# Latent attention and experts: two set-up stages taken into the phases that follow them

**Trace summary.** One profiled execution on the slowest core, in us unless ns is written; L12 is line 12 of the kernel. 1 busy time (PEld: TensorE's weight loads), 2 busy tenths in 40 slices (PEclk: granted clock), 3 DMA queues, 4 the chain that ended last, 5 costly groups with the idle time before them and its releaser, 6 DMA issues. The chain is left out here.

```text
span 2471.8 us, 49339 instructions
## 1 busy us (share of the span) xinstructions
PE 2068.9 (84%) x13983; PEld 1792.9 (73%) x13983; DVE 1678.2 (68%) x4186; ACT 1464.2 (59%) x3580; POOL 865.6 (35%) x1569
## 2 busy tenths in 40 slices
PE   3988989999988991489999997999999584598895
PEld 2777777777777771379899886889898472486774
DVE  3767667676766664568888874888888572243556
ACT  2776666676766661457877863787877431153431
POOL 2434233433434330025455430454445236302213
PEclk6999999999999995799999998999999656699997
DMA  3000000000000003500000000000000112134433
GB/s 115 1 18 19 18 31 22 14 22 15 20 18 22 15 9 111 170 1 0 0 0 0 0 0 0 0 0 0 0 0 0 58 64 98 63 104 127 150 101 111
DMA packets 66223, 93.71 MB, mean 38 GB/s; under 512 B 7712, under 2 KB 56736, under 8 KB 65952
## 3 DMA queue, kind: packets, MB, share of 16 engines
q1 hardware_dynamic: 59936, 75.40, 9.6%
q0 software_dynamic: 6144, 16.79, 2.2%
HBM read 50.22 MB, written 37.75 MB: 36 GB/s over the span
## 5 line engine op out<-in xcount | busy, mean ns | idle before, releaser
L379 POOL TENSOR_SCALAR wa_prob<-wa_prob,wa_rinv 128x192 f32<-128x192 f32 x512 | 242.1, 488 | 544.9 <-DVE wa_rinv L548 544.8
L1090 ACT CAST la_pThi<-la_b_t 128x512 fp32r<-128x512 f32 x512 | 294.3, 588 | 153.6 <-PE la_b_t L1311 141.6
L1150 DVE TENSOR_TENSOR la_pTlo<-la_b_t,la_pThi 128x512 fp32r<-128x512 f32 x512 | 342.3, 685 | 43.9 <-ACT la_pThi L1090 39.7
L1066 POOL TENSOR_SCALAR la_prob<-la_prob,la_rinv,la_level 128x1024 f32<-128x1024 f32 x256 | 304.6, 1200 | 80.3 <-DVE la_rinv L1192 80.3
L1183 DVE TENSOR_REDUCE la_nmax<-la_b_s 128x1 f32<-128x1024 f32 x256 | 311.4, 1218 | 23.3 <-PE la_b_s L1300 23.0
L1311 PE MATMUL la_b_t<-la_ident,la_prob 128*128 128x128 f32 x2048 | 302.6, 275 | 11.4 <-DVE la_pTlo L1150 6.2
L1103 ACT ACTIVATE la_prob<-la_b_s,la_nmax 128x1024 f32<-128x1024 f32 x256 | 288.2, 1126 | 9.0 <-DVE la_nmax L1183 9.0
L1311 PEld LDWEIGHTS la_b_t<-la_ident,la_prob 128*128 128x128 f32 x2048 | 236.5, 141 | 58.9 <-DVE la_pTlo L1150 42.4
L1320 PE MATMUL la_b_o<-la_pThi,la_v_st 128*128 128x256 f32 x1024 | 268.7, 297 | 0.0
L1320 PE MATMUL la_b_o<-la_pTlo,la_v_st 128*128 128x256 f32 x1024 | 253.0, 280 | 0.0
L439 ACT ACTIVATE wa_prob<-wa_prob,wa_nmax 128x192 f32<-128x192 f32 x512 | 229.4, 452 | 2.4 <-DVE wa_nmax L540 2.3
(11 more groups left out here) (300 smaller groups left out, 5572.2 us busy)
## 6 DMA issues: line engine op xcount, KB each, us to landing
x_sorted<-la_zeros SPq DMA_DIRECT2D x10, 1024.0 KB
ex_arena<-x_sorted SPq DMA_DIRECT2D x80, 128.0 KB
y_sorted<-ex_arena SPq DMA_DIRECT2D x80, 128.0 KB
ex_arena<-in_experts SPq DMA_DIRECT2D x9, 768.0 KB, 4.2
wa_xa<-in_x SPq DMA_DIRECT2D x8, 512.0 KB, 4.4
wa_v_st<-wa_v_st SPq DMA_DIRECT2D x16, 256.0 KB, 3.1
wa_xr<-in_x SPq DMA_DIRECT2D x8, 512.0 KB, 3.8
x_scratch<-wa_xr SPq DMA_DIRECT2D x8, 512.0 KB
```

What stands on the lines that cost most here:

```text
L379: x = nc.gpsimd.tensor_scalar(p, p, rinv[:, r, hd:hd + 1], 1.0, ALU.mult, ALU.mult)
L1066: nc.gpsimd.tensor_scalar(p, p, rinv[:, h:h + 1], level[:, h, j:j + 1], ALU.mult, ALU.mult).then_inc(S["pn"], 1)
L1090: nc.scalar.copy(pT[0][:, 4 * j:4 * j + 4, h % 2, :], b_t[j % 2][:].rearrange("p (k n) -> p k n", k=4)).then_inc(S["thi"], 1)
L1150: return nc.vector.tensor_tensor(out, psum, hi.bitcast(F32), ALU.subtract)
```

**Timings so far.**

| | before |
|---|---|
| median of 3 runs | 2465.14 us (2463.38 to 2468.73) |
| the profiled execution | 2473.52 us, span 2471.8 us |
| TensorE busy | 2068.9 us, 84% |
| VectorE busy | 1678.2 us, 68% |
| ScalarE busy | 1464.2 us, 59% |
| GpSimd busy | 865.6 us, 35% |
| windowed attention ends | 938 us |
| latent attention's first chunk, its last store | 1015 us, 1934 us |
| experts' first tile | 1960 us |

**Computes.**

```python
x = L0_attn_x                                   # (2, 2048, 256) f32
mod = (_silu(L0_c) @ L0_wmod).reshape(2, 6, 1, -1)
sa, ca, ga, sb, cb, gb = (mod[:, i] for i in range(6))
ga, gb = (sign(g) * max(abs(g), 0.25) for g in (ga, gb))
h = _layernorm(x) * (1 + ca) + sa
x = x + ga * attn(h)        # 16 heads of 64, causal window of 64, out @ Wo
h = _layernorm(x) * (1 + cb) + sb
x = x + gb * ffn(h)
# ffn(X): nx = rmsnorm(X, g1); 4 heads over one shared latent key and value (64 wide), all 2048 tokens
#         X = X + attn @ Wo.T; nx = rmsnorm(X, g2)
#         router over 8 experts, top 2; X + shared_swiglu(nx) + combined experts(nx)
```

**Modification.** The first phase's set-up makes all six modulation rows and both gates, and stores three rows in DRAM. The set-up block of the latent phase is gone: its loads come at the head of the phase, raw weights land in the prob buffer, and each chunk is normalised (VectorE), modulated (GpSimd) and squared (ScalarE) while the chunk ahead of it is projected; the batch and chunk loops are unrolled. ScalarE squares each finished tile in the attention loop for the experts' norm. The experts' set-up block is gone as well; its constants and small splits stand at the head of the phase's own block.

```diff
-                nc, sems, "wa0_", c2, A, (0, 1, 2), bc, (False, True, False))
+                nc, sems, "wa0_", c2, A, (0, 1, 2, 3, 4, 5), bc, (False, True, False, False, True, False))
...
+                sp.wait_ge(s_g2, 5)
+                sp.dma_start(A["rows"], bc[:, 3:6, :, :]).then_inc(s_rows, 16)
+                sp.wait_ge(s_rows, 16)
...
+                dve.wait_ge(s_g, 5)
+                floor_gate(nc, dve, bc[:, 5, :, :], gate_abs[:], s_g2)
...
-            load, mscalar, mtensor, mvector, (s_bc, n_bc) = modulation_rows(
-                nc, sems, "la0_", c2, A, (3, 4), bc, (False, True))
-            wload, wscalar, wvector = split_weights(nc, sems, "la0_w", [
-                ([(A["wq2"], rq[:])], rq[:], *flat4(wq)),
-                ([(A["wk2"], rk[:])], rk[:], *flat(wk)),
-                ([(A["wv2"], rv[:])], rv[:], *flat(wv)),
-                ([(A["wo2"], ro[0:64, :]), (A["wo2"], ro[64:P, :])], ro[:], *flat(wo))])
-            block = c2.enter_context(nc.Block())
...
-            def _(sp):
-                for g in range(NG):
-                    sp.dma_start(x2[:, g * CT:(g + 1) * CT, :], x1[:, g * CT:(g + 1) * CT, :]).then_inc(s_x, 16)
-                load(sp)
-                wload(sp)
-                sp.dma_start(g1[:], A["g1"].to_broadcast([P, D])).then_inc(s_g1, 16)
-                sp.wait_ge(s_g1, 16)
...
-                def squares(b, first):
-                    for k in range(4):
-                        act.wait_ge(s_h, first + k + 1)
-                        nc.scalar.activation(square[:], tile_at(first + k), ACT.Square,
-                                             accum_out=ms[:, bass.ds(first + k, 1)]).then_inc(s_sq, 1)
-                        act.wait_ge(s_sq, first + k + 1)
-                tiles(act, squares)
-                act.wait_ge(s_var, 2)
-                nc.scalar.activation(rrms[:], ms[:], ACT.Sqrt).then_inc(s_root, 1)
...
-                mvector(dve)
-                dve.wait_ge(s_x, 16 * NG)
-                for k in range(TT):
-                    nc.vector.bn_stats(stats[:, k, :], x2[:, k, :]).then_inc(s_bn, 1)
-                dve.wait_ge(s_bn, TT)
-                for k in range(TT):
-                    nc.vector.bn_aggr(mv[:, k, :], stats[:, k, :]).then_inc(s_ag, 1)
-                dve.wait_ge(s_ag, TT)
-                nc.vector.tensor_scalar(var[:], mv[:, :, 1], EPS_LN, None, ALU.add).then_inc(s_var, 1)
-                dve.wait_ge(s_root, 1)
-                nc.vector.reciprocal(rstd[:], rstd[:]).then_inc(s_rs, 1)
-                dve.wait_ge(s_rs, 1)
-                newton_rsqrt(nc, dve, rstd[:], var[:], newton[:], lambda k: dve.wait_ge(s_nwt, k), s_nwt)
-
-                def scale(b, first):
-                    for k in range(4):
-                        at = tile_at(first + k)
-                        nc.vector.scalar_tensor_tensor(out=at, in0=at, scalar=mv[:, bass.ds(first + k, 1), 0], in1=bc[:, 1, b, :],
-                                                       op0=ALU.subtract, op1=ALU.mult).then_inc(s_scaled, 1)
-                    for k in range(4):
-                        at = tile_at(first + k)
-                        dve.wait_ge(s_scaled, first + k + 1)
-                        dve.sem_inc(s_carrier, 1)
-                        nc.vector.scalar_tensor_tensor(out=at, in0=at, scalar=rstd[:, bass.ds(first + k, 1)], in1=bc[:, 0, b, :],
-                                                       op0=ALU.mult, op1=ALU.add).then_inc(s_h, 1)
-                tiles(dve, scale)
...
+        raw = [prob[:, 0, 0:1024], prob[:, 1, 0:256], prob[:, 1, 512:1024], prob[:, 2, 0:1024]]
+        parts = list(zip(raw, (flat4(wq), flat(wk), flat(wv), flat(wo))))
...
+            sp.dma_start(x2[:, 0:CT, :], x1[:, 0:CT, :]).then_inc(s_x[0], 16)
+            sp.dma_start(raw[0], A["wq2"]).then_inc(s_w[0], 16)
+            sp.dma_start(raw[1], A["wk2"]).then_inc(s_w[1], 16)
+            sp.dma_start(raw[2], A["wv2"]).then_inc(s_w[2], 16)
+            sp.dma_start(bc[:], A["rows"][:, 0:2, :, :]).then_inc(L["rows"], 16)
+            sp.dma_start(g1[:], A["g1"].to_broadcast([P, D])).then_inc(L["g1"], 16)
+            for half in range(2):
+                sp.dma_start(raw[3][DH * half:DH * half + DH, :], A["wo2"]).then_inc(s_w[3], 16)
+            for g in range(1, NG):
+                sp.dma_start(x2[:, g * CT:(g + 1) * CT, :], x1[:, g * CT:(g + 1) * CT, :]).then_inc(s_x[g], 16)
...
-            with eng.Fori(0, NB) as b:
+            for b in range(NB):
...
-                with eng.Fori(0, NC) as c:
+                for c in range(NC):
...
+            def modulate(g):
+                if g == 0:
+                    pool.wait_ge(L["rows"], 16)
+                for t in range(CT):
+                    at = of_tile(g, t)
+                    pool.wait_ge(L["xn"], g * CT + t + 1)
+                    nc.gpsimd.tensor_tensor(at, at, bc[:, 1, g // NC, :], ALU.mult).then_inc(L["hm"], 1)
+                    pool.wait_ge(L["hm"], g * CT + t + 1)
+                    nc.gpsimd.tensor_tensor(at, at, bc[:, 0, g // NC, :], ALU.add).then_inc(L["h"], 1)
+
+            def prep(need, b, c):
+                if b * NC + c + 1 < NG:
+                    modulate(b * NC + c + 1)
...
+            def root(g):
+                act.wait_ge(L["var"], g + 1)
+                nc.scalar.activation(rstd[:], var[:], ACT.Sqrt).then_inc(L["sd"], 1)
+
+            def squares(g):
+                for t in range(CT):
+                    act.wait_ge(L["h"], g * CT + t + 1)
+                    if g * CT + t:
+                        act.wait_ge(L["sq"], g * CT + t)
+                    nc.scalar.activation(square[:], of_tile(g, t), ACT.Square, accum_out=ms[:, t:t + 1]).then_inc(L["sq"], 1)
+
+            def root_mean(g):
+                act.wait_ge(L["ms"], g + 1)
+                nc.scalar.activation(rrms[:], ms[:], ACT.Sqrt).then_inc(L["sd2"], 1)
+
+            def begin():
+                for i, (src, (hi, lo)) in enumerate(parts):
+                    act.wait_ge(s_w[i], 16 if i < 3 else 32)
+                    nc.scalar.copy(hi, src).then_inc(L["wh"], 1)
+                root(0)
+                squares(0)
+                root_mean(0)
+
             def prep(need, b, c):
+                g = b * NC + c + 1
...
+                    if h == 0 and g < NG:
+                        root(g)
...
+                    if j == 1 and g < NG:
+                        squares(g)
...
+                if g < NG:
+                    root_mean(g)
...
+                if not first:
+                    residual_squares(need, b * NT + n - 1)
+
+            def residual_squares(need, n):
+
+                need("res", 0)
+                need("sqr", -1)
+                nc.scalar.activation(square[:], x2[:, bass.ds(n, 1), :].rearrange("p o d -> p (o d)"), ACT.Square,
+                                     accum_out=sum_squares[:, bass.ds(n, 1)]).then_inc(S["sqr"], 1)
...
+            def moments(g):
+                dve.wait_ge(s_x[g], 16)
+                for t in range(CT):
+                    nc.vector.bn_stats(stats[:, t, :], of_tile(g, t)).then_inc(L["bn"], 1)
+
+            def variances(g):
+                for t in range(CT):
+                    dve.wait_ge(L["bn"], g * CT + t + 1)
+                    nc.vector.bn_aggr(mv[:, t, :], stats[:, t, :]).then_inc(L["ag"], 1)
+                dve.wait_ge(L["ag"], g * CT + CT)
+                nc.vector.tensor_scalar(var[:], mv[:, :, 1], EPS_LN, None, ALU.add).then_inc(L["var"], 1)
+
+            def normalise(g):
+                dve.wait_ge(L["sd"], g + 1)
+                nc.vector.reciprocal(rstd[:], rstd[:]).then_inc(L["rs"], 1)
+                dve.wait_ge(L["rs"], g + 1)
+                newton_rsqrt(nc, dve, rstd[:], var[:], newton[:], lambda k: dve.wait_ge(L["nwt"], 3 * g + k), L["nwt"])
+                for t in range(CT):
+                    nc.vector.tensor_scalar(of_tile(g, t), of_tile(g, t), mv[:, t, 0:1], rstd[:, t:t + 1],
+                                            ALU.subtract, ALU.mult).then_inc(L["xn"], 1)
+
+            def mean_square(g):
+                dve.wait_ge(L["sq"], g * CT + CT)
+                nc.vector.tensor_scalar(ms[:], ms[:], 1.0 / D, EPS_RMS, ALU.mult, ALU.add).then_inc(L["ms"], 1)
+
             def tokens(g):
 
+                dve.wait_ge(L["sd2"], g + 1)
+                nc.vector.reciprocal(rrms[:], rrms[:]).then_inc(L["rs2"], 1)
+                dve.wait_ge(L["rs2"], g + 1)
+                newton_rsqrt(nc, dve, rrms[:], ms[:], newton2[:], lambda k: dve.wait_ge(L["nwt2"], 3 * g + k), L["nwt2"])
+                if g == 0:
+                    dve.wait_ge(L["g1"], 16)
                 for t in range(CT):
-                    at = x2[:, bass.ds(g * CT + t, 1), :].rearrange("p o d -> p (o d)")
-                    nc.vector.scalar_tensor_tensor(out=xa[:, t, :], in0=at, scalar=rrms[:, bass.ds(g * CT + t, 1)], in1=g1[:],
```

(101 more changed lines are left out.)

138 lines of the change are left out of this document (24 added, 114 removed).

**After the run.** The kernel needs nearly the same time, 0.27% more.

Before: 2468.39 us, median of 42 runs (2462.59 to 2476.42). After: 2475.54 us, median of 42 runs (2467.29 to 2480.34). The ratio is 1.0027, 95% interval 1.0021 to 1.0034: the change costs about 7 us, where 12 us less was forecast.

The account below looks back on a forecast made before the run. It took two set-ups with TensorE nearly idle (77 and 26 us) as the removable time, with part of the gain given back: 2465 - 46 - 14 + 10 + 29 + 9 = 2453 us, 8 times in 10 between 2432 and 2471 us.

Parts of the forecast that it names:

- Set-up before the latent attention: Between the first phase and the latent attention: first transposes some 32 us after the 77 us window opens, 46 us saved.
- Set-up before the experts: Before the experts: row set-up and 32 squares go, about 12 us of 26 stay, 14 us saved.
- First set-up: At the kernel's start: twelve modulation products instead of six, a second gate (2.8 us), three more loads (2 us); 10 us lost.
- The projection chunks: Latent attention's projection: transposes wait about 4.2 us longer for new tokens in six chunks; with the turn, 29 us lost.
- the turn into the first attention tiles: From projection chunks to attention tiles: a loss counted with six chunks of about 4.2 us in the 29 us.
- GpSimd's length: In each projection chunk's chain: eight GpSimd operations of 0.735 us and their waits, 7 us.
- The square in the attention tile: ScalarE in the 24 us attention tile: one more 0.61 us square against 0.27 us slack; 0.3 us for 30 tiles, 9 us.
- The forecast's other way: Tiles and chunks: square costs 20 us, chunks lose 6 us each (12 us more), 2476 us; slower by over 0.2%: 0.18.

**Why the prediction was wrong: the saved set-ups were spent in the projection chunks.**

**The main cause.** The two set-up stages gave back 41.9 and 12.8 us, 54.7 together, close to the 60 forecast. The eight projection chunks of the latent attention took 37.0 us of it again (60.8 to 85.5 us in the first batch, 62.2 to 74.5 in the second), the longer first set-up 12.7 us, and the attention tiles 4.8 us. That is 54.5 us, so the gain was spent again. In a chunk that prepares the next one, the squares, the mean squares, the root, its Newton steps and the four scaled tiles all run after TensorE's last product, and TensorE waits 5.60 us for them where it waited 1.18, six times; and after this wait its granted clock is 0.50, so that the products that follow are slow as well. The second chunk took 21.1 us and not 14.1.

**Set-up before the latent attention: right in kind, 4 us too much.** Forecast was 46 us saved; 41.9 were. Two things lengthen this stage. The root of the first chunk was placed behind four weight casts on ScalarE, and the last cast waited 4.46 us for its weights to land, and VectorE stood idle for 7.21 us until the root. And with the modulation on VectorE in place of GpSimd the stage was 2.4 us shorter. No run moved the root alone.

**Set-up before the experts: held.** 14 us forecast, 12.8 measured; 11.9 us remain of 24.7, for the landing, cast and remainder of the shared expert.

**First set-up: 10 us forecast, 12.7 measured.** The kernel before with this part alone added took 10.0 us longer (ratio 1.0043, 1.0027 to 1.0060), and its first moments came 12.5 us later, so this part is shown by itself. The six products cost 6.4 us, the second gate 2.8 us and the loads 3.5 us, where the forecast put 2 on the loads. This alone cancels the saving before the experts.

**The projection chunks: the step that failed.** The forecast was 4.2 us of waiting for each of six chunks and about as much for the turn into the first attention tiles, 29 us in all; 37.0 were measured. The wait itself was right: it grew by 4.4 us (1.18 to 5.60), 26.4 us for the six. What was put at nothing is the clock behind the wait. In the third chunk of the first batch, which lost 6.6 us (14.1 to 20.7), 4.4 us are waiting, 0.5 us lie between the first of eight transposes and the first product (the transposes alone went from 1.10 to 1.94 us), and 1.9 us on the first six pairs of products (2.88 to 4.76 us), which started 0.86 us apart for as long as the clock stood at its lower level of 1.2 GHz; the rest ran 0.2 us faster. With twenty further products filling the wait, this chunk kept its clock at 1.00 and took 18.2 us, though its chain hadn't changed, and the kernel took 0.5% less than the kernel before.

The clock cost this much only where the kernel before had kept it. Two chunks of the first batch lost 7.0 and 6.6 us. Two of the second batch, which in the kernel before had taken 16.8 and 16.9 us at a lowered clock, lost 3.6 and 3.5 us, less than the wait alone. The six lost 30.3 us together, so the longer waits leave 3.9 us, the clock above all. The turn into the first tiles took 6.0 us more and the time ahead of the first remainders 0.6. Of the 8.0 us by which the 37.0 exceed the forecast, the clock is thus about half, and the turn some 2. The last chunk of the second batch prepares nothing and took 14.1 us for 14.0.

**Why the chain stood so late.** It wasn't GpSimd's length, which the forecast had in the chain with 7 us: with the modulation on VectorE the tiles were ready 2.6 us before the first square and the chunk still took 20.7 to 21.0 us. A part is ScalarE's order. The squares stood behind its wait for the last v product, though the last tile from GpSimd was all but ready; put ahead of that wait, they ended 1.2 us earlier counted from the first v copy, and the chunks took 19.0 to 20.1 us. The other part is VectorE's room. With the whole chain a chunk ahead, and nothing of it left before the last v copy, TensorE still waited 2.8 us and a chunk took 17.7 to 18.4 us: VectorE had 14.0 us of work in a period of 17.8 and got to the last q remainder only after the products had ended. So moving the chain brings 2 to 3 us back in a chunk (17.7 to 18.4 us beside 20.5), and 11.4 us in the kernel on the chip where both were timed (2460.39 and 2471.82 us). What remains is work of VectorE that no longer has a stage of its own.

**The square in the attention tile: forecast at more than three times its cost.** 9 us forecast (0.3 us in each of 30 tiles); over fifteen steady tile periods of each batch it was 0.8 and 2.0 us, about 0.09 us for each tile. The other 2.0 of the 4.8 us lie ahead of the first finished tiles, 1.9 of them in the second batch, and weren't followed up. The square takes its 0.61 us, and ScalarE's slack of 0.27 us is gone, but TensorE was busy for 349 of 355 us in these tiles and hardly waited for it.

The forecast's other way, at 2476 us, met the measured time by luck. It had a chunk lose 6 us because VectorE is slowed beside GpSimd, and the square cost 20 us in the tiles. Two chunks did lose about that, and the normalising did take 2.3 us and not 1.4, but with the modulation on VectorE it took 1.38 us and the chunk was no shorter; and the square cost 2.8 us.

**The sum again, with the measured terms:** -41.9 - 12.8 + 12.7 + 37.0 + 4.8 is -0.2 us, and the two traces differ by -1.1 us. The forecast had -12. The projection chunks are the largest part of the difference (8.0 us), then the set-up before the latent attention (4.1), the first set-up (2.7) and the one before the experts (1.2); the tiles go the other way (-4.2).

**What stays open.** The timed runs put the change at +7 us (1.0027, 1.0021 to 1.0034), and the traces hold -1: they show why nothing was gained, and not why 7 us were lost. In another set of runs the changed kernel and the kernel before took 2471.82 and 2470.84 us (1.0003, 0.9989 to 1.0018). The chunks took nearly the same in both traces of the changed kernel (83.5 and 74.5 us beside 85.5 and 74.5). The profiled execution of the kernel before was 5.1 us above its median and that of the changed kernel 3.1 us below its own, which accounts for the distance between -1 and +7, but not for its cause. One part of the cause may be the clock in unchanged code: the kernel before took 62.2 us for the second batch's chunks in its profiled execution and 57.0 us in one with only the first set-up lengthened, so the chunks may have cost the change up to 5 us more in the timed runs than the pair of traces shows. This is argued from two traces and not shown.

**What to carry to other kernels.**

A serial set-up that is spread over the stages behind it has to fit into the slack of every engine it uses there, and its last link must not stand after the last product: add up each engine's busy time over one period first (VectorE came to 14.0 us of 17.8 here), then look for what each engine waits for just ahead of the new work (1.2 us in each chunk for the squares here). Where TensorE's wait grows from 1 us to 5, price the products behind it at the lower clock as well; here that added about 2.4 us to 4.4 in a chunk that had kept its clock before, and nothing in one that had not. And a set-up that is merged into an earlier one isn't free: six products, a gate and three loads ahead of the first tile cost 12.7 us, as much as the stage before the experts gave back.

**What the chip showed that was not expected.**

**The clock falls after short waits, and then in unchanged code too.** With the long wait filled by twenty products, TensorE stood still for about 1.0 and 1.56 us in a chunk, with only the eight transposes between the two waits, and in some chunks the clock fell all the same. Timeline of TensorE at the start of the fourth chunk of that kernel:

```profile
1046.65 1.17 PE L1292 MATMUL la_b_s<-la_nxThi,la_wqhi 128*128 128x512 f32 x2 [1.56 <-DVE la_nxTlo L1133]
1047.61 1.06 PE L1292 MATMUL la_b_s<-la_nxTlo,la_wqhi 128*128 128x512 f32 x2
```

The same pair took 0.73 and 0.62 us one chunk earlier behind the same idle 1.56 us. The kernel before shows it too: behind the same waits of 1.18 and 1.73 us its chunks took 14.1 us in one batch and 16.8 in the next, where the first pair of products took 1.22 us and not 0.72.

**VectorE is slowed beside GpSimd in its own on-chip work.** The four normalising operations on 128x256 floats took 2.29 to 2.30 us while GpSimd modulated, and 1.38 us in the kernel where GpSimd had nothing to do. The four scaled tiles took 1.67 us at the end of a chunk and 2.59 us in its middle, beside GpSimd. The Trainium skill (SBUF — State Buffer, section "SBUF: two separate sides") says that the two engines share a port pair under an exclusive lock. This trace agrees: of the four normalising operations of the third chunk the first took 0.41 us, with GpSimd idle, and the third took 0.83 us, from 1039.36 to 1040.19, just past the end of the GpSimd operation beside it (1039.21 to 1040.05).

**A chip's own level matters at this size.** The same kernel before took 2468.39 us (42 runs), 2472.15, 2470.84 and 2475.22 us (medians of 12, 17 and 29 runs) in four sets of runs, of which the last three were on three different chips. That is up to 7 us, as much as the change itself, so only times of runs on the same chip were set against each other above.
